# A fused state-space scan and sign-weight FFN: input reload in four pieces, later softplus, split adding DMAs, a last step without them

**Profile.** How to read it: one execution, slowest core, us unless ns; L and a number is a source line. 1 busy time by engine, 2 the same in 40 slices (tenths; PEclk the granted TensorE clock), 3 DMA queues, 4 the chain that set the end, 5 groups by cost and what they waited for, 6 DMA issues and landing times.

```text
span 4269.6 us, 67320 instructions; the slowest of 8 cores (4233.6 to 4269.6 us)
## 1 busy us (share of the span) xinstructions
PE 3805.4 (89%) x18048; PEld 1723.9 (40%) x18048; DVE 3782.5 (89%) x2449; ACT 2749.0 (64%) x6479; POOL 3455.7 (81%) x2256
## 2 busy tenths in 40 slices
PE   2677786699999998899988999899998999999999
PEld 1223332244444444344433444344443444444444
DVE  2988898899999998899988999899998999899997
ACT  3888777777547775477544775467654776556643
POOL 1778787798888887788877888788887888889986
PEclk8989898899999999999999999999999999999999
DMA  6788899889999999999999899998999989998998
GB/s 202 240 265 259 266 311 292 276 214 220 258 267 239 222 231 245 242 239 221 241 244 242 219 229 245 264 238 215 227 258 258 244 211 238 241 249 200 215 231 219
DMA packets 421288, 1028.63 MB, mean 241 GB/s; under 512 B 108944, under 2 KB 109104, under 8 KB 388656
## 3 DMA queue, kind: packets, MB, share of 16 engines
q1 hardware_dynamic: 357264, 681.97, 49.9%
q0 software_dynamic: 62208, 339.77, 41.0%
q10 hardware_dynamic: 1440, 2.58, 0.2%
HBM read 566.72 MB, written 117.70 MB: 160 GB/s over the span
## 4 chain that ended last, share of the span: by engine, by line
PE 33%; DMA 22%; DVE 18%; issue 15%; ACT 6%; POOL 4%; SPq 1%; DVEq 0%; ACTq 0%; POOLq 0%
PE ps_f L452 31%; DVE ps_h L689 14%; DMA wr<-scr_w 8%; DMA acc<-w_t 8%; DMA ld<-w 2%; ACT ps_h L623 2%; POOL Bu L832 2%; ACT wr L589 1%; DVE ps_h L721 1%; PE ps_m L421 1%; DMA out<-zf 1%; DMA osc_sb<-osc 1%; POOL xq L885 1%; DVE xq L744 1%; DVE w_t L726 1%
## 5 line engine op out<-in xcount | busy, mean ns | idle before, releaser
L832 POOL TENSOR_TENSOR Bu<-u,bct 128x1022 f32<-128x1022 f32 (+1 forms) x1024 | 2289.5, 2261 | 679.3 <-DVE ps_h L689 678.4
L689 DVE TENSOR_TENSOR_SCAN ps_h<-ps_h,Bu 128x1024 f32<-128x1024 f32 x1024 | 2344.2, 2289 | 188.9 <-ACT Bu L632 104.5
L452 PE MATMUL ps_f<-hid,wr 128*128 128x512 bf16 x8192 | 1866.6, 388 | 220.8 <-DMA wr<-scr_w 116.3
L452 PE MATMUL ps_f<-xn,wr 128*128 128x512 bf16 x8192 | 1842.2, 385 | 160.4 <-ACT wr L589 119.2
L623 ACT ACTIVATE ps_h<-delta,negA 128x511 f32<-128x511 f32 x2048 | 1329.6, 681 | 438.1 <-DVE w_t L726 251.3
L452 PEld LDWEIGHTS ps_f<-hid,wr 128*128 128x128 fp8e4 x8192 | 806.7, 100 | 1243.8 <-issue 351.8
L452 PEld LDWEIGHTS ps_f<-xn,wr 128*128 128x128 fp8e4 x8192 | 803.6, 99 | 1161.4 <-issue 251.2
L726 DVE TENSOR_TENSOR w_t<-ps_h,bct 128x1024 f32<-128x1024 f32 x708 | 867.2, 1225 | 141.5 <-DMA acc<-w_t 71.1
L614 ACT COPY st<-ps_h 128x2 f32<-128x2 f32 x708 | 109.6, 155 | 573.9 <-DVE w_t L726 472.9
L656 ACT ACTIVATE hid<-ps_f,usc_sb 128x512 bf16<-128x512 f32 x512 | 346.1, 677 | 41.4 <-PE ps_f L452 41.4
L726 DVE TENSOR_TENSOR acc<-ps_h,bct 128x1024 f32<-128x1024 f32 x256 | 313.6, 1225 | 37.1 <-POOL xq L885 11.8
(11 more groups left out here) (70 smaller groups left out, 1558.4 us busy)
## 6 DMA issues: line engine op xcount, KB each, us to landing
wr<-scr_w SPq DMA_DIRECT2D x896, 256.0 KB, 6.1
acc<-w_t POOLq DMA_DIRECT2D x216, 1024.0 KB, 8.7
acc<-w_t POOLq DMA_DIRECT2D x216, 512.0 KB, 9.9
ld<-w SPq DMA_DIRECT2D x129, 512.0 KB, 7.5
ld<-x SPq DMA_DIRECT2D x98, 512.0 KB, 8.3
hid<-w SPq DMA_DIRECT2D x64, 512.0 KB, 6.4
xq<-xt SPq DMA_DIRECT2D x128, 256.0 KB, 6.0
scr_w<-wr SPq DMA_DIRECT2D x128, 256.0 KB, 8.0
```

Source lines behind the costliest of these rows:

```text
L452: ins = pe.matmul(ps_f[:, b * 512:(b + 1) * 512], wslot(m)[:, i * 128:(i + 1) * 128], rhs, start=(i == 0 and (j < NJ or q == 0)), stop=(i ...
L689: dve.tensor_tensor_scan(bank, bank, Bu[:, b * 1024:(b + 1) * 1024], 0.0, ALU.mult, ALU.add).then_inc(s_scan, 1)
L832: pool.tensor_tensor(by_state(Bu[:, b * 1024:(b + 1) * 1024])[:, :, t0:TT], uslot(s)[:, t0:TT].unsqueeze(1).to_broadcast([128, 2, TT - t0] ...
```

**Old kernel.**

- median of 3 runs: 4271.57 us (4269.8 to 4671.01)
- the profiled execution: 4270.97 us, span of its slowest core 4269.6 us
- spans of the 8 cores: 4233.6 to 4269.6 us
- PE busy: 3805.4 us (89%)
- DVE busy: 3782.5 us (89%)
- POOL busy: 3455.7 us (81%)
- ACT busy: 2749.0 us (64%)
- DMA engines, mean: 241 GB/s, 1028.63 MB

**Computes.**

```python
x  = L0_attn_x                                   # (16, 2048, 2048) f32
xn = layernorm(x)
# scan branch (R = 128, N = 16 states per channel)
xz = einsum('btd,rd->btr', xn, W_xproj)          # -> delta_r (128), B (16), C (16)
delta = softplus(einsum('btr,dr->btd', delta_r, W_dt) + b_dt)
A  = -exp(A_log)
dA = exp(delta[..., None] * A)
Bu = delta[..., None] * B[:, :, None, :] * xn[..., None]
h_t = dA_t * h_(t-1) + Bu_t                      # along the 2048 tokens
y  = sum_n(h * C) + xn * D_param
# FFN branch, 2048 -> 8192 -> 2048
hidden = relu(einsum('bsd,hd->bsh', xn, sign(up_weight)) * up_scale)
ffn = einsum('bsh,dh->bsd', hidden, sign(down_weight)) * down_scale * output_scale
out = x + y + ffn
```

**Patch.** Four edits. (1) The next tile's FFN input `xn` is reloaded (2 MB from `scr_x`) by four transfers 6 or more positions apart, each waiting for its own piece of `scr_x`, where all four were issued in a row. (2) Softplus of a step comes 6 half positions later in ACT's order, the D-term write 5 later, and DVE's addition of it 4 later. (3) The products of group 1 are added by two 512 KB DMAs, each with a semaphore of its own; each waits for the group 0 half before it, and DVE waits by halves for the slot. (4) The last step uses no adding DMAs: its pairs 2 to 4 are added on DVE in PSUM and its pairs 5 to 7 on POOL, as the first 20 steps do it. For the last two steps the FFN product is added onto `xq` straight, without the way over `scr_y`.

```diff
@@ -132,9 +132,21 @@
     return NDC * (k - k // SEQ - 1) + s % NDC + 1
 
 
+def early(s):
+    return s < SA or s == STEPS - 1
+
+
 def in_bank(P):
 
-    return P < SA * PPS and P % PPS in (2, 3, 4)
+    return early(P // PPS) and P % PPS in (2, 3, 4)
+
+
+def bank_no(s):
+    return 3 * s if s < SA else 3 * SA
+
+
+def direct(s):
+    return s >= STEPS - 2
 
 
 def st_no(P):
@@ -248,8 +260,10 @@
         o_store_at = by_half([p + 2 for p in f_pos])
         w_store_at = by_half([unit_pos(m) + 0.6 for m in range(UPT)])
         w_load_at = by_half([unit_pos(m + UPT - NWR) + 2.1 for m in range(NU - UPT)])
-        xn_load_at = by_half([max(unit_pos((k - 1) * UPT + NJ) + 1, 256 * (k - 1) + 224)
-                              if k > 1 else unit_pos(UPT) - 7 for k in range(1, NT)])
+        xn_load_at = by_half([max(unit_pos((k - 1) * UPT + NJ) + 1 + 6 * ts,
+                                  256 * (k - 1) + 135 + 32 * ts)
+                              if k > 1 else unit_pos(UPT) - 7
+                              for k in range(1, NT) for ts in range(4)])
 
 
         s_x0 = [sem(f"s_x0{i}") for i in range(4)]
...
@@ -516,7 +531,7 @@
             act.copy(dr[:, 0:TT], ps_f[:, 0:512]).then_inc(s_dr0, 1)
 
             for h in range(H_LO, H_HI):
-                s, o = divmod(h + 33, 32)
+                s, o = divmod(h + 27, 32)
                 if o == 0 and 0 <= s < STEPS:
                     c = s % NDC
                     act.wait_ge(s_dmm, s + 1)
@@ -632,7 +647,7 @@
                         act.copy(by_state(Bu[:, P % LB * 1024:(P % LB + 1) * 1024])[:, :, 0],
                                  dA0[:, f:f + 2]).then_inc(s_put, 1)
 
-                s, o = divmod(h - 1, 32)
+                s, o = divmod(h - 6, 32)
                 if o == 0 and 0 <= s < STEPS:
                     c = s % NDC
                     act.wait_ge(s_sp, min(s + 2, STEPS))
@@ -698,11 +713,18 @@
                     else:
                         i = j // 2 - 1
                         to = gslot(s, i)[:, j % 2 * 1024:(j % 2 + 1) * 1024]
-                        if s < SA:
+                        if s == STEPS - 1:
+                            if j == 5:
+                                dve.wait_ge(*group_free(3 * s - 1))
+                            else:
+                                dve.wait_ge(s_dpair2[j % 2], 16 * (s - SA))
+                        elif s < SA:
                             if j == 5 and s:
                                 dve.wait_ge(*group_free(3 * s - 1))
                         elif (3 * s + i - 2) % 3 == 0 and 3 * s + i - 2 >= 3 * SA:
                             dve.wait_ge(s_dpair[j % 2], 16 * (s - SA + 1))
+                        elif (3 * s + i - 2) % 3 == 1 and 3 * s + i - 2 >= 3 * SA:
+                            dve.wait_ge(s_dpair2[j % 2], 16 * (s - SA))
                         elif j % 2 == 0:
                             dve.wait_ge(*group_free(3 * s + i - 2))
                     if c == 0 and j in (0, 1, 4):
@@ -714,7 +736,7 @@
                     of_c = bct[:, (16 + 2 * j) * TT:(18 + 2 * j) * TT]
                     if in_bank(P):
                         col = 2 * P % (NDC * N)
-                        n = 3 * s + j - 1
+                        n = bank_no(s) + j - 1
                         dve.tensor_copy(st[:, col:col + 2],
                                         by_state(bank)[:, :, TT - 1]).then_inc(s_st0, 1)
                         dve.wait_ge(s_st0, n)
@@ -730,14 +752,19 @@
                     m = s // NDC * UPT + NJ + 4 * c + 3
                     b = turn[m] % NFB
                     dve.wait_ge(s_mm, m + 1)
-                    dve.wait_ge(s_zf[s % 2], 16 * (s // 2 + 1))
+                    if direct(s):
+                        dve.wait_ge(s_y, s + 1)
+                        dve.wait_ge(s_os[s % 2], 16 * (s // 2))
+                    else:
+                        dve.wait_ge(s_zf[s % 2], 16 * (s // 2 + 1))
                     if s == 0:
                         dve.wait_ge(s_ds, 1)
                     dve.scalar_tensor_tensor(zslot(s), ps_f[:, b * 512:(b + 1) * 512],
-                                             dsos[:, c:c + 1], zslot(s),
+                                             dsos[:, c:c + 1],
+                                             tslot(s) if direct(s) else zslot(s),
                                              ALU.mult, ALU.add).then_inc(s_oadd, 1)
 
-                s, o = divmod(h - 6, 32)
+                s, o = divmod(h - 10, 32)
                 if o == 0 and 0 <= s < STEPS:
                     dve.wait_ge(s_dx, s + 1)
                     dve.wait_ge(s_xt[s % 3], 16 * (s // 3 + 1))
@@ -837,38 +864,41 @@
 
                 P, o = divmod(h - 1, 4)
                 s, j = divmod(P, PPS)
-                if o == 0 and 0 <= s < SA and j >= 5:
+                if o == 0 and 0 <= s < STEPS and early(s) and j >= 5:
                     half = aslot(s)[:, j % 2 * 1024:(j % 2 + 1) * 1024]
                     pool.wait_ge(s_w, P + 1)
                     if j == 7:
-                        pool.wait_ge(s_padd, 3 * s + 1)
+                        pool.wait_ge(s_padd, bank_no(s) + 1)
                     pool.tensor_tensor(half, half,
                                        gslot(s, j // 2 - 1)[:, j % 2 * 1024:(j % 2 + 1) * 1024],
                                        ALU.add).then_inc(s_padd, 1)
 
                 for at, e in ((9, 0), (13, 1)):
                     s, o = divmod(h - at, 32)
-                    if o == 0 and SA <= s < STEPS:
+                    if o == 0 and SA <= s < STEPS - 1:
                         pool.wait_ge(s_w, 8 * s + 3 + e)
                         pool.dma_start(aslot(s)[:, e * 1024:(e + 1) * 1024],
                                        gslot(s, 0)[:, e * 1024:(e + 1) * 1024],
                                        accum_op=ALU.add).then_inc(s_dpair[e], 16)
-                s, o = divmod(h - 25, 32)
-                if o == 0 and SA <= s < STEPS:
-                    pool.wait_ge(s_w, 8 * s + 6)
+                for at, e in ((21, 0), (25, 1)):
+                    s, o = divmod(h - at, 32)
+                    if o == 0 and SA <= s < STEPS - 1:
+                        pool.wait_ge(s_w, 8 * s + 5 + e)
+                        pool.wait_ge(s_dpair[e], 16 * (s - SA + 1))
+                        pool.dma_start(aslot(s)[:, e * 1024:(e + 1) * 1024],
+                                       gslot(s, 1)[:, e * 1024:(e + 1) * 1024],
+                                       accum_op=ALU.add).then_inc(s_dpair2[e], 16)
+                s, o = divmod(h - 37, 32)
+                if o == 0 and SA <= s < STEPS - 1:
+                    pool.wait_ge(s_w, 8 * s + 8)
                     for e in range(2):
-                        pool.wait_ge(s_dpair[e], 16 * (s - SA + 1))
-                    pool.dma_start(aslot(s), gslot(s, 1), accum_op=ALU.add).then_inc(s_dadd[1], 16)
-                s, o = divmod(h - 37, 32)
-                if o == 0 and SA <= s < STEPS:
-                    pool.wait_ge(s_w, 8 * s + 8)
-                    pool.wait_ge(s_dadd[1], 16 * (s - SA + 1))
+                        pool.wait_ge(s_dpair2[e], 16 * (s - SA + 1))
                     pool.dma_start(aslot(s), gslot(s, 2), accum_op=ALU.add).then_inc(s_dadd[2], 16)
                 s, o = divmod(h - 49, 32)
                 if o == 0 and 0 <= s < STEPS:
                     a = aslot(s)
-                    if s < SA:
-                        pool.wait_ge(s_padd, 3 * s + 3)
+                    if early(s):
+                        pool.wait_ge(s_padd, bank_no(s) + 3)
                     else:
                         pool.wait_ge(s_dadd[2], 16 * (s - SA + 1))
                     pool.tensor_tensor(a[:, 0:1024], a[:, 0:1024], a[:, 1024:2048],
@@ -977,16 +1007,13 @@
                         :, ts * 128:(ts + 1) * 128], bc[:, :]).then_inc(s_bs, 16)
 
                 for i in xn_load_at.get(h, ()):
-                    k = i + 1
+                    k, ts = i // 4 + 1, i % 4
                     sp.wait_ge(s_mm, (k - 1) * UPT + NJ)
-                    sp.wait_ge(s_xss, 64 * (k + 1))
-                    if k == 1:
-                        for e in range(NLD + 7, NLD + 11):
-                            if turns[e]:
-                                sp.wait_ge(*last_used(e))
-                    for ts in range(4):
-                        sp.dma_start(xn[:, ts * 2048:(ts + 1) * 2048],
-                                     scr_x[k, ts]).then_inc(s_xn, 16)
+                    sp.wait_ge(s_xss, 64 * k + 16 * (ts + 1))
+                    if k == 1 and turns[NLD + 7 + ts]:
+                        sp.wait_ge(*last_used(NLD + 7 + ts))
+                    sp.dma_start(xn[:, ts * 2048:(ts + 1) * 2048],
+                                 scr_x[k, ts]).then_inc(s_xn, 16)
 
                 for i in w_load_at.get(h, ()):
                     m = i + UPT
@@ -1001,11 +1028,13 @@
                         sp.wait_ge(s_ys[s % 3], 16 * (s // 3))
```

(14 more changed lines are left out.)

**Forecast.** From 1190 us on, nearly full PE (FFN) and DVE (scan) pace each other through fixed orders; only idle time can be won. It counted 50 us plus 3 at the end: 4271.6 - 53, about 4218 us, range 4150 to 4266.

**After the run.** The kernel now needs 3.1% less time.

The kernel after takes 4140.89 us (median of 3 runs, 4139.22 to 4306.81) against 4271.57 us: a ratio of 0.9694, 95% interval [0.9652, 0.9736], so 131 us or 3.1% faster.

The account below looks back on a forecast made before the run.

Parts of the forecast that it names:

- the overlap: Between PE and DVE: gains do not add, as each waits for the other; DVE gains 60 us, counted as 50 us.
- Softplus later: ACT's order: softplus 6 half positions later lets most of ACT's waits run out, taking 45 of 83.6 us off DVE.
- Reload in pieces: PE's weight waits: seven reloads, each like the one before an 8.21 us stall, make about 57 us; 35 taken off PE.
- Split of group 1: DVE's waits for adding DMAs: halves of group 1 release slots earlier, group 2 keeps its waits; 15 of 66.5 us.
- The end: Last step: its adding DMAs lie mostly beside PE's work; removing them gives 2 to 3 of 5.6 us behind PE.
- The strongest rival: Later D-term addition holds ps_m; PE waits some 4 us in half the steps, ending at 4285 us; no separate chance.

**Why the prediction was wrong.**

It named the right two causes and the right direction, but forecast a gain of 53 us, and 131 us were measured (4271.57 to 4140.89 us, below the 4150 us at which its range ended). The main cause of the measured outcome is the pair of later softplus and split reload: with just these two the kernel took 4155.68 us (ratio 0.9725, interval [0.9651, 0.9800]), 107 to 117 of the 131 us, as one takes the times of the kernel before on that chip. Of the two the softplus order weighs more: putting it back into the kernel after cost 88 us (4228.97 us), putting the reload back cost 44 us (4185.27 us).

The step that failed is the overlap: the prediction took 60 us off DVE's waits and 35 us off PE's, and counted the 95 us as 50, since each engine waits for the other. Without that discount its sum would have been 98 us. What is missing beyond it is that the gains more than added, and that PE's busy time fell, for which the sum had nothing.

- **Softplus later takes 45 of DVE's 83.6 us of waiting for ACT.** Right mechanism, too small: from 1190 to 4070 us that wait fell to 18.7 us in the kernel after, 65 us less, and ACT's own wait at softplus from 156.7 to 2.5 us. The edit alone made the kernel 52 us faster by the ratio (0.9879, 4213.65 us). ACT's waits for PE as a whole stayed at 229 us; they moved from in front of the decays to in front of the relu and the input copies.
- **Reload in pieces takes 35 us off PE.** The size was right for the wait: with this edit alone PE waited 34.5 us less for weights (125.2 to 90.7 us), and the kernel gained 25 us (4246.27 us). SP had issued the four transfers in 1.73 us at 3699.35 us; a weight load issued right behind them at 3701.19 us landed only 15.6 us later, where the median over the kernel is 6.1 us, and the ring of four slots ran dry for 8.21 us. A reload of `zf` that SP had issued just ahead of the four, at 3698.64 us, landed in 4.0 us, and two adding DMAs of 512 KB that POOL issued at 3707.37 and 3710.90 us took 10.9 and 10.6 us against a median of 9.9 us, so what SP had queued behind the burst was late and not every transfer. "On each SDMA engine descriptors are consumed in ring order", says the Trainium skill, DMA: Bandwidth & Descriptors, Queues, rings and completion order, of the queue of one issuing engine; the trace agrees, since the weight load was late behind 2 MB that SP had put ahead of it.
- **The gains of PE and DVE do not add, 60 and 35 us count as 50.** This step failed. They more than added: 52 us and 25 us alone, 107 to 117 us together. With the softplus alone DVE ran ahead and then stood 39.4 us at its addition of the FFN product (7.1 us before), while PE still had its stalls of 6.3 to 11.0 us behind the reloads; with the reload alone PE was ready sooner but DVE still waited 70.2 us for ACT. Here the two engines did not share one pool of gain, of which a second edit finds less. The reading that fits these rows is that each edit alone is held back by the stalls of the other engine. That the waits drop further with both edits is measured (DVE at that addition 13.9 us, PE for weights 70.3 us against 105.5 and 90.7 us with either alone); which wait turned into which in the 30 to 40 us beyond the sum was not followed one by one, so that part of the cause stays open.
- **No term for the clock.** PE's busy time fell by 39.4 us with the same 18048 matmuls, and no part of the sum held that. (In the mean of the six cores of each profile that have all of these matmuls on record it is 34 us, from 3796 to 3763 us.) In the kernel before, PE stood for 8.21 us from 3708.7 us on. Granted clock and matmuls of the stretches around it (start:end, length, PE busy and count, clock, DMA share, GB/s):

```profile
3702.00:3708.00 6.00, 6.00 (x30) 1.00 0.96 318
3710.00:3716.00 6.00, 0.00 (x0) 0.63 1.03 234
3716.00:3719.00 3.00, 2.05 (x5) 0.50 1.07 246
3719.00:3723.00 4.00, 4.00 (x13) 0.64 0.91 274
3723.00:3733.00 10.00, 10.00 (x48) 1.00 0.83 169
```

  The clock fell from its upper level (2.4 GHz, 1.00) to the lower (1.2 GHz, 0.50) in the stall and was only regained some us after the matmuls had started again, so the 64 matmuls behind it took 16.38 us, where 64 at the full clock take 13.81 us. A stall of 8.21 us thus cost 10.8 us. The Trainium skill, TensorE: Matmul & The Clock Gate, Part 1: The HAM clock gate, says that the throttled state is the default and that activity releases it; the trace agrees. The mean clock of the slowest core rose from 0.962 to 0.972. But the long stalls behind the reload are not where most of this came back: by the same mean of six cores, PE was busy 3791 us with the split reload alone, 3779 us with the later softplus alone and 3770 us with both. Shorter stalls cost clock too (after one of 4.19 us in the kernel before, 64 matmuls took 16.32 us), and with the split reload alone PE still waited for weights 56 times.
- **Split of group 1: 15 of 66.5 us.** About right for the wait: with only the split undone, DVE waited 53.7 us for the adding DMAs instead of 33.4 us, so the split took off 20 us; most of the rest of the fall from 66.1 us came with the pair (47.1 us with just these two). In time that kernel took 4152.86 us, 12 us more, or 22 us as one takes the times of the kernel before on its chip, and that is not clear of the interval.
- **The end: 2 to 3 us and no more.** Right. The time behind PE's last matmul fell from 5.6 to 3.4 us, and with the split left out in either case, the old last step took 4155.68 us and the new one 4152.86 us, 3 us. Three adding DMAs of the last step (8.5, 7.8 and 8.0 us) did stand in the chain that ended last, but beside them PE worked without a gap for 70.7 us, until 4263.96 us.
- **The strongest rival, that the later D-term addition holds the bank and PE with it.** Did not happen: no wait of PE for that addition shows among its waits, and those for the copies of ACT out of `ps_m` fell from 7.7 + 7.2 us to 7.1 + 2.2 us.

**What to carry to other kernels.**

When two nearly full engines meet through a third that works in a fixed order, ask what the third holds back while it waits: moving a wait from in front of the urgent work to behind it gains, though the total of that engine's waits stays. Do not discount a second edit only because the first one draws on the same slack; here each took stalls off a different engine of the pair and was worth more with the other. So forecast them together, and price each both alone and by undoing it in the full change. Each TensorE stall of 4.19, 8.21 and 10.07 us in the kernel before cost more than its length; add what the rows behind it show at the lower clock.

**What the runs showed of the hardware.**

A burst of 2 MB on a queue does its harm behind the burst: the next 256 KB load of the same queue took 15.6 us from issue to landing against a median of 6.1 us, and a 256 KB reload issued ahead of the burst took 4.0 us, while the DMA engines went on at 234 to 318 GB/s. The engines had room: in the kernel after, they moved 245 GB/s from 1190 to 4070 us where they moved 236 GB/s before, at busy shares of 0.96 and 0.93. A busy share of 0.93 was no bound here.

A short wait left the clock as it was: in the kernel after, behind one of 1.49 us, 192 matmuls took 41.60 us (0.217 us each, the full rate). In the kernel before, 64 took 16.32 us behind a stall of 4.19 us and 16.38 us behind one of 8.21 us, where the full rate gives 13.81 us, and 48 took 13.09 us behind one of 10.07 us, where it gives 10.4 us: in these three rows the loss was 2.5 to 2.7 us, while the stalls differ by a factor of two.
